# Four of the weight pieces before the recurrence, the others loaded and multiplied in its first 24 slots

## The chip, the cores and the metric

One core of a Trainium2 chip. The metric is device time in microseconds from one launch, the median of several runs. Engines are named as in the profile: PE (TensorE matmul), PEld (its weight load), DVE (VectorE), ACT (ScalarE), POOL (GpSimd), SP (SyncE, which only issues transfers here).

## The reference

The input `x` is 16 sequences of 512 steps of 512 features, `cond` is 16 x 512. Four layers, each added to `x`:

```
x = x + L0(x, cond, Wx, Wh, b)        # LSTM: a = x_t Wx + h Wh + b; c = f*c + i*g; h = o*tanh(c)
x = x + L1(x, cond, conv, Wp, Ws, ...) # causal conv whose taps are cond, two projections, a scan, y Wo + bo
x = x + L2(x, cond, base, w1, w2, ...) # v = gelu(layernorm(cond) w1 + b1) w2 + b2 -> x_a, x_b of rank 8;
                                       # x + x (base + x_a x_b^T)
x = x + L3(cond, x, W, alpha)          # gate = sigmoid(h Wg + z Wz + b); h = tanh(h*(1-alpha) + gate*z)
```

L0 and L3 are recurrences of 512 steps. L2's low-rank factors depend on `cond` alone: w2 is 512 x 8192, 16 MB, and its product is formed once.

## The kernel before

Every matmul is made of bf16 parts: a float32 weight is split into a high half (a cast) and a low half (weight minus high half), and three products of halves are added. Activations are split likewise.

**Set-up.** SyncE loads `small_params`, `cond`, the first chunk of `x` and then 15 pieces of 2 MB (`N_PIECES`, L317) into two buffers of `stage`. Pieces 0 to 5 are Wh, Wx, base with Wz, and the rest; for each, ACT casts (L465) and DVE subtracts (L826). Piece 6 is w1: PE multiplies it with the normed `cond` (L620), ACT applies gelu (L470). Pieces 7 to 14 are w2: ACT casts a quarter (L480), DVE subtracts (L839, `w2_low`), PE multiplies it (L633, L637), and after four quarters DVE adds the bias and splits the factor (L848 to L856, `low_rank_tile`). After that a transpose (L643), a memset (L864) and the split of the second factor (L866, L868). `setup_dve` then reaches `SETUP_DVE`: POOL makes the low half of the first `x` chunk (L343, `x_low`), PE opens its banks (L757, L758), ACT puts the biases into them (`preset`, L491), and the input products of the first step (L658) follow.

**The recurrence.** 36 chunks of 16 slots, a slot being one step of L0 and, six slots and three chunks later, one of L3. In a slot PE multiplies the state (`state_products`, L689 to L709), then `side_products` of the other layers, then the input products of the next slot. DVE transposes the gate sums (L1000, L1006), adds the two halves (L1003, L1009), forms the products and the new cell state (L1013, L1023), and after ACT's tanh (L539) the new state and its split (L1029, L1033, L1036). ACT resets the banks with the bias (L491) and applies sigmoid and tanh (L524, L525, L531). `side_work` (DVE), `conv_products` and casts (ACT), `conv_adds` and `low` (POOL) are the convolution, scan and splits of L1 and L2, put by hand at a slot of the chunk. They work on chunk c-1 in chunk c, so in chunk 0 there is nothing of it but the load, cast and low half of the next `x` chunk.

The order on each engine is the program's order; waits are on semaphores. The loops of slots are written out for the first six chunks, then run in a loop.

Of the kernel before, what the change touches and what calls it, by code (L numbers as in the profile page):

```python
# [5 lines left out]
B = 16  # L6
T = 512
D = 512
P = 128
KT = D // P  # L10
S = 16
# [9 lines left out]
R = 8  # L21
# [20 lines left out]
SETUP_DVE = DVE_LORA + 4 * KT + 2 * KT + 4  # L42
PE_HIDDEN = 2
K_DVE = 2
# [28 lines left out]
def lora_read(t):  # L73

    return DVE_LORA + (4 * t if t < KT else 2 * KT + 2 * t) + 2
# [5 lines left out]
def cond_resid_kernel(nc, xT, cond_row, small, pieces, outT):  # L81
# [6 lines left out]
    with ctx:  # L88
# [87 lines left out]
        w2_s = [conv_s, x2_s]  # L176
        hid_s = v_s[0][:, 0:2 * W1]
        lrt = stage[:, 2 * PIECE:2 * PIECE + KT * P]
# [9 lines left out]
        small_in, piece_in = sem("small_in"), [sem("piece_in_even"), sem("piece_in_odd")]  # L188
        piece_hi, piece_split = sem("piece_hi"), sem("piece_split")
# [115 lines left out]
        def _(sync):  # L305
# [3 lines left out]
            for n in range(N_PIECES):  # L309

                if 2 <= n < 8:
                    sync.wait_ge(piece_split, n - 1)
                elif n == 8:
                    sync.wait_ge(setup_pe, PE_HIDDEN)
                elif n > 8:
                    sync.wait_ge(w2_lo, KT * (n - 8))
                sync.dma_start(stage[:, (n % 2) * PIECE:(n % 2 + 1) * PIECE], pieces[n, :, :]).then_inc(piece_in[n % 2], 16)  # L317

            sync.wait_ge(x_split_lo, 2)
            sync.dma_start(x_in[:, :], xT[1, :, :]).then_inc(x_loaded, 16)  # L320
            sync.wait_ge(setup_dve, SETUP_DVE)

            def body(c, p):
                if has_l0(c):
                    if not (isinstance(c, int) and c == 0):
                        sync.wait_ge(win_done, KT * c)
                    sync.dma_start(x_res[:, :], xT[c, :, :]).then_inc(res_loaded, 16)
# [13 lines left out]
        def _(pool):  # L341
# [22 lines left out]
            pool.wait_ge(setup_dve, SETUP_DVE)  # L364
# [31 lines left out]

            def body(c, p):
                for s in range(S):
# [46 lines left out]
        def _(act):  # L445
# [6 lines left out]

            act.wait_ge(small_in, 32)
# [8 lines left out]

            for n, (dst, at) in enumerate(places):
# [21 lines left out]

            x_high(1, 0)
# [60 lines left out]

            def body(c, p):
                for s in range(S):
                    recurrences(c, p, s)  # L550
                    if s in (1, 3) and has_z(c, 1):
# [14 lines left out]
                    if s == 6 and has_mid(c):  # L566
                        if not (isinstance(c, int) and c == 1):
# [30 lines left out]
        def _(pe):  # L598
# [17 lines left out]
            pe.wait_ge(piece_in[0], 16 * 4)  # L616
            pe.wait_ge(setup_dve, DVE_AE)
            for it in range(KT):
                for k in range(KT):
                    ins = mm(p_p[:, 64 + it * B:64 + (it + 1) * B], stage[:, k * D + it * P:k * D + (it + 1) * P],  # L620
# [3 lines left out]
            pe.wait_ge(setup_dve, DVE_LORA)  # L624
            for t in range(2 * KT):
                if t >= 2:
                    pe.wait_ge(setup_dve, lora_read(t - 2))
                for k in range(KT):
# [500 lines left out]
```

## Time and profile before

| | us |
|---|---|
| median of 3 runs (3255.07 to 3256.26) | 3255.4 |
| the profiled execution | 3252.0 |
| its span, first to last instruction | 3249.9 |
| PE / DVE / ACT / POOL busy | 2880.3 / 2582.9 / 1708.7 / 1255.9 |
| granted TensorE clock, mean | 0.980 |

The page has six parts: busy time of each engine; the span in 40 slices of 81 us, the busy share of each in tenths; the transfer queues; the chain that ended last; the costliest groups; the transfers. Of the chain, PE has 60%, DVE 23%, ACT 8%. In the slices PE is at 1, 4, 8, 8, 8 tenths and then at 9 to the end, and the transfer engines are at 6 and 4 tenths in the first two and at nothing after.

### The profile page before, as it was taken

Reading aid. Unit: us, or ns where it says so; the run is one execution under the profiler, and the core shown is the slowest. Engines: PE = TensorE matmul, PEld = TensorE weight load, DVE = VectorE, ACT = ScalarE, POOL = GpSimd, SP = SyncE. Lnnn points to the kernel's source line nnn. Section 1 sums busy time; section 2 is a strip of 40 time slices with the busy share of each in tenths; the row PEclk is TensorE's granted clock in tenths of the full one; section 3 lists DMA queues with packets and bytes.
Section 4 is the critical chain, followed back from the end, with each engine's and each line's share of the span. In section 5 each row is a group of like instructions: output and inputs, shape, how many; then the busy total and the mean of one; then the engine's idle time right before and its main releaser. Section 6 shows DMA issues by size and latency. Waiting matters only on the chain.

```text
span 3249.9 us, 226869 instructions
## 1 busy us (share of the span) xinstructions
PE 2880.3 (89%) x102314; PEld 2152.5 (66%) x102314; DVE 2582.9 (79%) x7146; ACT 1708.7 (53%) x4791; POOL 1255.9 (39%) x1542
## 2 busy tenths in 40 slices
PE   1488999999999999999999999999999999999765
PEld 1355677777676777677667777766677767767553
DVE  4668888888888888888888888888888888888864
ACT  4446655555555555555555555555555555555532
POOL 0014434443443444434434444344344443443520
PEclk9999999999999999999999999999999999999875
DMA  6400000000000000000000000000000000000000
GB/s 265 152 17 17 17 18 24 24 18 24 18 24 19 24 25 24 18 24 24 18 18 25 24 25 18 24 23 20 18 24 25 24 18 24 18 25 18 17 16 15
DMA packets 17492, 98.61 MB, mean 30 GB/s; under 512 B 1840, under 2 KB 1840, under 8 KB 14528
## 3 DMA queue, kind: packets, MB, share of 16 engines
q1 hardware_dynamic: 16448, 83.51, 6.8%
q8 instruction: 799, 13.09, 1.6%
q14 instruction: 245, 2.01, 0.2%
HBM read 66.73 MB, written 16.78 MB: 26 GB/s over the span
## 4 chain that ended last, share of the span: by engine, by line
PE 60%; DVE 23%; ACT 8%; issue 6%; DMA 2%; DVEq 0%; POOL 0%; POOLq 0%; SPq 0%; ACTq 0%
PE p_fig L658 15%; PE p_fig L694 9%; PE p_fig L689 7%; PE p_m L723 5%; PE p_og L709 5%; PE p_og L666 5%; PE p_og L675 4%; PE p_og L700 4%; PE p_proj L606 4%; DVE gates_turned L1000 3%; DVE o_gate_turned L1006 2%; DVE p_c_pre_g L1023 2%; DVE states_split L1036 2%; DMA stage<-pieces_dram 2%; DVE fc_hl_ig_gz L1018 2%
## 5 line engine op out<-in xcount | busy, mean ns | idle before, releaser
L362 POOL TENSOR_TENSOR conv<-conv,conv_products 128x256 f32<-128x256 f32 x960 | 695.4, 738 | 1202.8 <-DVE o_gate_sums L1009 1113.6
L491 ACT ACTIVATE p_fig<-small_params 128x384 f32<-128x384 f32 x513 | 253.6, 494 | 924.5 <-DVE gates_turned L1000 917.5
L658 PE MATMUL p_fig<-wx_lo,x_split 128*32 128x384 bf16 x8192 | 427.8, 329 | 131.3 <-ACT p_fig L491 129.6
L1000 DVE STREAM_TRANSPOSE gates_turned<-p_fig 128x384 f32<-128x384 f32 x512 | 296.9, 580 | 248.2 <-PE p_fig L694 217.0
L694 PE MATMUL p_fig<-wh_hi,states_split 128*32 128x384 bf16 x8192 | 425.5, 327 | 24.9 <-DVE states_split L1036 23.8
L689 PE MATMUL p_fig<-wh_lo,states_split 128*32 128x384 bf16 x8192 | 426.2, 327 | 5.4 <-issue 1.4
L658 PE MATMUL p_fig<-wx_hi,x_split 128*32 128x384 bf16 x8192 | 422.6, 326 | 0.0
L509 ACT ACTIVATE conv_products<-stage,small_params 128x256 f32<-128x256 f32 x960 | 420.6, 497 | 0.0
L885 DVE SCALAR_TENSOR_TENSOR p_conv<-stage,small_params,p_conv 128x256 f32<-128x256 f32 x896 | 402.8, 477 | 0.0
L658 PEld LDWEIGHTS p_fig<-wx_lo,x_split 128*32 128x32 bf16 x8192 | 172.1, 96 | 290.4 <-ACT p_fig L491 169.5
L1036 DVE TENSOR_TENSOR states_split<-stage,states_split 128x128 bf16<-128x128 f32 (+1 forms) x566 | 294.6, 520 | 59.6
L694 PEld LDWEIGHTS p_fig<-wh_hi,states_split 128*32 128x32 bf16 x8192 | 208.2, 97 | 175.0 <-DVE states_split L1036 77.4
L658 PEld LDWEIGHTS p_fig<-wx_hi,x_split 128*32 128x32 bf16 x8192 | 220.1, 97 | 113.4 <-issue 0.9
L539 ACT ACTIVATE stage<-p_c_pre_g 128x128 f32<-128x128 f32 (+1 forms) x566 | 151.1, 267 | 264.1 <-DVE p_c_pre_g L1023 261.8
L1006 DVE STREAM_TRANSPOSE o_gate_turned<-p_og 128x256 f32<-128x256 f32 (+1 forms) x566 | 238.7, 422 | 60.3 <-PE p_og L709 58.8
L531 ACT ACTIVATE p_o_one_leak_gate<-o_gate_sums 128x128 f32<-128x128 f32 (+1 forms) x566 | 152.7, 270 | 239.7 <-DVE o_gate_sums L1009 237.5
L675 PE MATMUL p_og<-base_wz_lo,z_split 128*32 128x128 bf16 x8192 | 211.6, 225 | 47.1 <-ACT p_og L491 44.8
L689 PEld LDWEIGHTS p_fig<-wh_lo,states_split 128*32 128x32 bf16 x8192 | 189.3, 97 | 81.7 <-DVE states_split L1029 18.3
L709 PE MATMUL p_og<-wg_wp_ws_wo_lo,states_split 128*32 128x128 bf16 x8192 | 216.5, 225 | 28.8 <-DVE states_split L1036 25.6
L1023 DVE TENSOR_TENSOR p_c_pre_g<-fc_hl_ig_gz 128x128 f32<-128x128 f32 (+1 forms) x566 | 220.5, 390 | 19.3
L709 PE MATMUL p_og<-wg_wp_ws_wo_hi,states_split 128*32 128x128 bf16 x8192 | 222.4, 225 | 10.6 <-issue 9.8
L343 POOL TENSOR_TENSOR z_split<-stage,z_split 128x256 bf16<-128x256 f32 x128 | 87.8, 686 | 353.6 <-DVE p_c_pre_g L1023 352.2
(160 smaller groups left out, 6348.8 us busy)
## 6 DMA issues: line engine op xcount, KB each, us to landing
stage<-pieces_dram SPq DMA_DIRECT2D x15, 2048.0 KB, 8.3
x_in<-xT_dram SPq DMA_DIRECT2D x34, 512.0 KB, 3.2
x_res<-xT_dram SPq DMA_DIRECT2D x32, 512.0 KB, 3.7
out_dram<-stage SPq DMA_DIRECT2D x32, 512.0 KB, 2.9
small_params<-small_dram SPq DMA_DIRECT2D x1, 620.0 KB, 3.3
conv_products<-cond_dram SPq DMA_DIRECT2D x1, 32.0 KB, 3.2
```

Source lines behind the costliest of these rows:

```text
L362: nc.gpsimd.tensor_tensor(t, t, prod[:, (n % RING) * C:(n % RING + 1) * C], ALU.add).then_inc(conv_add, 1)
L509: ins = nc.scalar.activation(prod[:, (n % RING) * C:(n % RING + 1) * C], src, ACT.Identity, scale=w)
L658: mm(rows(p_a, j, 0, NA), x_stat(pn, k, sn), gates(wx, a, k, j, 0, NA), start=False, stop=False, skip_group_check=True)
L675: mm(rows(p_b, j, P, P), z_stat(q, k, t), wzs(a, k, j), start=False, stop=False, skip_group_check=True)
L689: mm(rows(p_a, j, 0, NA), hs[:, k * HS:k * HS + 2 * B], gates(wh, 1, k, j, 0, NA), start=False, stop=False, skip_group_check=True)
L694: ins = mm(rows(p_a, j, 0, NA), hs[:, k * HS + B:k * HS + 3 * B], gates(wh, 0, k, j, 0, NA), start=False, stop=k == KT - 1, skip_group_che ...
L709: ins = mm(rows(p_b, j, P, P), hs[:, (KT + k) * HS + at:(KT + k) * HS + at + 2 * B], wgs(a, k, j), start=False, stop=a == 0 and k == KT - ...
L885: ins = stt(tile(p_c if j < TAPS - 1 else conv, k), src, w, tile(p_c, k), ALU.mult, ALU.add)
L1000: nc.vector.transpose(tza[:, :], p_a[:, 0:NA]).then_inc(a_turn, 1)
L1006: nc.vector.transpose(tzb[:, lo * P:hi * P], p_b[:, lo * P:hi * P]).then_inc(b_turn, 1)
L1023: tt(cpg[:, lo * W1:hi * W1], mm_[:, lo * W1:hi * W1], mm_[:, (2 + lo) * W1:(2 + hi) * W1], ALU.add).then_inc(cp_new, 1)
L1036: tt(h_v[:, lo * KT:hi * KT, 2, :].rearrange("p (x k) b -> p x k b", k=KT), parts_at(h0_at, h3_at, lo, hi).rearrange("p x (k b) -> p x k b ...
```

## The change

Before the first slot only four pieces (Wh, Wx) are split. w1 is loaded behind piece 1 into the free part of `stage` and of `x_res`. The others come as 20 halves of 1 MB (`BG_ALL`): 16 of w2 (`BG_W2`), then 4 of base, Wz and the rest, through two buffers in `hist3` and `z3`, which the first chunks do not use. Half h is cast by ACT at the end of slot h+2, its low half is made by POOL in slot h+3 (before: DVE), its products by PE in slot h+4. DVE does the low-rank sums and splits at the start of slots 6 to 23. `w2_s` has four buffers for two. `x_high` of the first chunk is done before the pieces, and POOL's `x_low` no longer waits for the set-up.

```diff
-SETUP_DVE = DVE_LORA + 4 * KT + 2 * KT + 4
+SETUP_DVE = DVE_LORA + 1
+BG = 2048
+BG_W2 = 4 * KT
+BG_ALL = BG_W2 + 4
+BG_ACT, BG_POOL, BG_PE, BG_LORA = 2, 3, 4, 6
+PLACES = 4
+PLACED = PLACES + 4
-        w2_s = [conv_s, x2_s]
+        w2_s = [[z3_s[:, n * R * P:(n + 1) * R * P] for n in (2 * q, 2 * q + 1)] for q in range(2)]
+        w2_s += [[t[:, :] for t in conv_s], [t[:, :] for t in x2_s]]
+        bg = [hist3, z3]
...
@@ SyncE @@
+            for n in range(PLACES):
+                if n >= 2:
                     sync.wait_ge(piece_split, n - 1)
                 sync.dma_start(stage[:, (n % 2) * PIECE:(n % 2 + 1) * PIECE], pieces[n, :, :]).then_inc(piece_in[n % 2], 16)
+                if n == 1:
+                    sync.dma_start(stage[:, 2 * PIECE:2 * PIECE + (KT - 1) * D], pieces[6, :, 0:(KT - 1) * D]).then_inc(w1_in, 16)
+                    sync.dma_start(x_res[:, 0:D], pieces[6, :, (KT - 1) * D:KT * D]).then_inc(w1_in, 16)
             sync.wait_ge(x_split_lo, 2)
             sync.dma_start(x_in[:, :], xT[1, :, :]).then_inc(x_loaded, 16)
-            sync.wait_ge(setup_dve, SETUP_DVE)
+            sync.wait_ge(piece_split, PLACES)
+            for h in range(BG_ALL):
+                if 2 <= h < BG_W2 + 2:
+                    sync.wait_ge(w2_lo, 2 * (h - 1))
+                elif h >= BG_W2 + 2:
+                    sync.wait_ge(piece_split, PLACES + h - 1 - BG_W2)
...
+                sync.dma_start(bg[h % 2], src).then_inc(bg_in[h % 2], 16)
+                if h == 1:
+                    sync.wait_ge(setup_pe, PE_HIDDEN)
+                    sync.dma_start(x_res[:, :], xT[0, :, :]).then_inc(res_loaded, 16)
...
@@ POOL @@
-            pool.wait_ge(setup_dve, SETUP_DVE)
             x_low(1, 0, 0)
             x_low(1, 0, 1)
+            def background(h):
+                if h < BG_W2:
+                    for q in (2 * h, 2 * h + 1):
+                        pool.wait_ge(w2_hi, q + 1)
+                        low(w2_s[q % 4][1], w2_part(q), w2_s[q % 4][0], w2_lo)
+                else:
+                    pool.wait_ge(piece_hi, PLACES + h - BG_W2 + 1)
+                    dst, at = bg_place(h)
+                    low(dst[1][:, at:at + BG], bg[h % 2], dst[0][:, at:at + BG], piece_split)
                     if slot:
                         pool.wait_ge(cp_new, n + 1)
                     conv_adds(c, adds[1:])
+                    if isinstance(c, int) and 0 <= n - BG_POOL < BG_ALL:
+                        background(n - BG_POOL)
...
@@ ACT @@
+            x_high(1, 0)
             for n, (dst, at) in enumerate(places):
...
+            def background(h):
+                act.wait_ge(bg_in[h % 2], 16 * (h // 2 + 1))
+                if h < BG_W2:
+                    for q in (2 * h, 2 * h + 1):
+                        if q >= 4:
+                            act.wait_ge(w2_mm, q - 3)
+                        nc.scalar.activation(w2_s[q % 4][0], w2_part(q), ACT.Copy).then_inc(w2_hi, 1)
+                else:
+                    dst, at = bg_place(h)
+                    nc.scalar.activation(dst[0][:, at:at + BG], bg[h % 2], ACT.Copy).then_inc(piece_hi, 1)
             def body(c, p):
                 for s in range(S):
                     recurrences(c, p, s)
+                    if isinstance(c, int) and 0 <= S * c + s - BG_ACT < BG_ALL:
+                        background(S * c + s - BG_ACT)
...
@@ PE: background(h) is the old loop's body for quarters 2h and 2h + 1, turn_low_rank the four transposes @@
             def side_products(c, s):
+                h = S * c + s - BG_PE
+                if 0 <= h < BG_W2:
+                    background(h)
+                if h == BG_W2 + 1:
+                    turn_low_rank()
+                if (c, s) == (1, 9):
+                    pe.wait_ge(piece_split, PLACED)
+                    pe.wait_ge(lora_op, LORA_OPS)
...
@@ DVE: background(n), called at the START of slot n @@
+                t, odd = divmod(n - BG_LORA, 2)
+                if 0 <= t < 2 * KT and not odd:
+                    low_rank_sums(t)
+                if 0 <= t < KT and odd:
+                    low_rank_split(t)
+                if t == 2 * KT and not odd:
+                    dve.wait_ge(setup_pe, PE_HIDDEN + 1)
+                    lora(nc.vector.tensor_copy(lrb[0][:, :], p_p[:, :]))
+                if t == 2 * KT and odd:
+                    dve.wait_ge(lora_op, n_lora[0])
+                    lora(tt(lrb[1][:, :], p_p[:, :], lrb[0][:, :], ALU.subtract))
+                    dve.wait_ge(piece_split, PLACED)
+                    lora(nc.vector.tensor_copy(hist3[:, (2 * S - 1) * W1:2 * S * W1], par("cond")))
```

## Rows read from the trace of the kernel before

**Rows 1.** Chain of waits, 0 to 140 us: start us, us, engine, line.

```profile
by line: DMA stage<-pieces_dram 48.8%; DVE conv_lo L839 7.0%; ACT conv_hi L480 6.1%; PE p_proj L620 5.0%; DVE wh_lo L826 3.2%; DVE wx_lo L826 3.2%; DVE base_wz_lo L826 3.2%; ACT wh_hi L465 2.6%; ACT wx_hi L465 2.6%; ACT base_wz_hi L465 2.6%
...
133.65 2.27 POOL x_split L343 x2
```

**Rows 2.** Busy time by stretch: PE, PEld, DVE, ACT, POOL; clock; transfers.

```profile
44.70:133.70 89.00, 26.51 (x548) 23.96 (x549) 56.91 (x64) 43.04 (x40) 0.05 (x1) 1.00 0.61 234
...
156.19:241.61 85.42, 70.57 (x2446) 49.85 (x2436) 53.58 (x182) 37.03 (x128) 9.44 (x12) 1.00 0.05 16
```

**Rows 3.** Timeline of the set-up: start us, us, engine, line, operation [idle before].

```profile
38.80 4.42 DVE L826 TENSOR_TENSOR wx_lo<-stage,wx_hi 128x4096 bf16<-128x4096 f32 x1 [1.73 <-ACT wx_hi L465]
...
55.67 1.28 ACT L470 ACT_TABLE_LOAD   x1
...
69.03 0.77 ACT L470 ACTIVATE x<-p_proj,small_params 128x16 f32<-128x16 f32 x4 [12.08 <-PE p_proj L620]
...
70.06 0.23 DVE L832 TENSOR_TENSOR lora_v_hi<-x,lora_v_hi 128x64 bf16<-128x64 f32 x1
...
131.35 0.86 DVE L864 MEMSET stage<- 128x960 f32 x1 [1.51 <-PE p_proj L643]
...
133.72 0.48 PE L757 MATMUL p_fig<-wh_hi 128*128 128x384 bf16 x1 [2.71 <-DVE lora_b_lo L868]
...
134.50 0.49 ACT L491 ACTIVATE p_fig<-small_params 128x384 f32<-128x384 f32 x1 [6.64 <-PE p_og L758]
```

**Rows 4.** Timeline of one slot (14) of the first chunk.

```profile
205.22 0.58 DVE L1000 STREAM_TRANSPOSE gates_turned<-p_fig 128x384 f32<-128x384 f32 x1 [1.36 <-PE p_fig L694]
205.83 0.49 ACT L491 ACTIVATE p_fig<-small_params 128x384 f32<-128x384 f32 x1 [2.69 <-DVE gates_turned L1000]
205.83 0.36 DVE L1003 TENSOR_TENSOR fig_sums<-gates_turned 128x192 f32<-128x192 f32 x1
...
207.10 0.23 DVE L1023 TENSOR_TENSOR p_c_pre_g<-fc_hl_ig_gz 128x64 f32<-128x64 f32 x1
...
208.07 0.23 DVE L1036 TENSOR_TENSOR states_split<-stage,states_split 128x64 bf16<-128x64 f32 x1
...
208.79 0.82 PE L694 MATMUL p_fig<-wh_hi,states_split 128*32 128x384 bf16 x16
...
209.66 0.58 DVE L1000 STREAM_TRANSPOSE gates_turned<-p_fig 128x384 f32<-128x384 f32 x1 [1.36 <-PE p_fig L694]
```

**Rows 5.** Timeline of the first w2 quarters in the set-up.

```profile
69.67 1.07 ACT L480 ACTIVATE conv_hi<-stage 128x1024 bf16<-128x1024 f32 x1
...
70.62 1.07 ACT L480 ACTIVATE x_hi<-stage 128x1024 bf16<-128x1024 f32 x1
...
72.15 0.38 PE L633 MATMUL p_m<-lora_v_hi,conv_hi 128*128 128x32 bf16 x8 [3.15 <-DVE conv_lo L839]
```

**Rows 6.** Groups of POOL, shapes apart: busy us, mean ns | idle before.

```profile
L343 POOL TENSOR_TENSOR z_split<-stage,z_split 128x256 bf16<-128x256 f32 x128 | 87.8, 686 | 353.6 <-DVE p_c_pre_g L1023 352.2 <-DVE o_gate_sums L1009 1.4
```

**Rows 7.** Timeline of POOL and DVE, twice where both work at once.

```profile
198.59 2.28 POOL L343 TENSOR_TENSOR x_split<-x_in,x_split 128x512 bf16<-128x512 f32 x2 [62.67 <-DVE p_c_pre_g L1023]
...
199.07 0.76 DVE L1036 TENSOR_TENSOR states_split<-stage,states_split 128x64 bf16<-128x64 f32 x1
...
247.70 0.73 POOL L362 TENSOR_TENSOR conv<-conv,conv_products 128x256 f32<-128x256 f32 x1 [1.46 <-DVE o_gate_sums L1009]
...
248.03 0.48 DVE L1023 TENSOR_TENSOR p_c_pre_g<-fc_hl_ig_gz 128x64 f32<-128x64 f32 x1
```

**Rows 8.** Transfers of the page: count, KB each, us from issue to landing.

```profile
stage<-pieces_dram SPq DMA_DIRECT2D x15, 2048.0 KB, 8.3
x_in<-xT_dram SPq DMA_DIRECT2D x34, 512.0 KB, 3.2
x_res<-xT_dram SPq DMA_DIRECT2D x32, 512.0 KB, 3.7
```

**Rows 9.** Groups of ACT, shapes apart, from 139 to 242 us.

```profile
L509 ACT ACTIVATE conv_products<-stage,small_params 128x256 f32<-128x256 f32 x10 | 4.3, 498 | 0.0
```

More of the change, by code:

```diff
@@ L73, in lora_read @@
 def lora_read(t):
-    return DVE_LORA + (4 * t if t < KT else 2 * KT + 2 * t) + 2
+    return (4 * t if t < KT else 2 * KT + 2 * t) + 2
 N_PIECES = 7 + 2 * KT
@@ L566, in body @@
                     if s == 6 and has_mid(c):
-                        if not (isinstance(c, int) and c == 1):
+                        if isinstance(c, int) and c == 1:
+                            act.wait_ge(w2_mm, 2 * BG_W2)
+                        else:
                             act.wait_ge(proj_mm, c - 1)
@@ L619, in _, with background @@
                 for k in range(KT):
-                    ins = mm(p_p[:, 64 + it * B:64 + (it + 1) * B], stage[:, k * D + it * P:k * D + (it + 1) * P],
+                    ins = mm(p_p[:, 64 + it * B:64 + (it + 1) * B], w1_at(k, it),
                              ae[:, k * B:(k + 1) * B], start=k == 0, stop=k == KT - 1)
             ins.then_inc(setup_pe, 1)
[L624 to L628, printed above, removed]
-                    q = t * KT + k
+            def background(h):
+                t = h // 2
+                if h == 0:
+                    pe.wait_ge(setup_dve, DVE_LORA)
+                if h % 2 == 0 and t >= 2:
+                    pe.wait_ge(lora_op, lora_read(t - 2))
+                for q in (2 * h, 2 * h + 1):
+                    k = q % KT
                     pe.wait_ge(w2_hi, q + 1)
@@ L640, in _, with turn_low_rank @@
                     ins.then_inc(w2_mm, 1)
-            pe.wait_ge(setup_dve, lora_read(2 * KT - 1))
-            for t in range(KT):
-                ins = nc.tensor.transpose(p_p[:, t * P:(t + 1) * P], lrt[:, t * P:(t + 1) * P], par("ident"))
-            ins.then_inc(setup_pe, 1)
+            def turn_low_rank():
+                pe.wait_ge(lora_op, lora_read(2 * KT - 1))
+                for t in range(KT):
+                    ins = nc.tensor.transpose(p_p[:, t * P:(t + 1) * P], lrt[:, t * P:(t + 1) * P], par("ident"))
+                ins.then_inc(setup_pe, 1)
             def input_products(c, p, s, first):
@@ L833, in _, with lora, low_rank_sums @@
             assert n_setup[0] == DVE_LORA, n_setup[0]
[L835 to L841 removed]
+            setup(nc.vector.memset(win_of(1)[:, :, C:C + HALO], 0.0))
+            assert n_setup[0] == SETUP_DVE, n_setup[0]
+            settled()
+            n_lora = [0]
+            def lora(ins):
+                ins.then_inc(lora_op, 1)
+                n_lora[0] += 1
+            def low_rank_sums(t):
                 dve.wait_ge(w2_mm, KT * (t + 1))
[L844 removed]
+                dve.wait_ge(lora_op, n_lora[0])
                 b2 = sp[:, SMALL["b2"].start + t * R:SMALL["b2"].start + (t + 1) * R]
@@ L952, in side_work @@
             def side_work(c, p, s, place):
+                if place == START and isinstance(c, int) and c < 2:
+                    background(S * c + s)
                 if has_z(c):
```

94 lines of the change are left out of this document (36 added, 58 removed).

## The prediction

> **What bounds the kernel now.** I read the chain of waits over the first 140 us first. Nearly half of that stretch is the arrival of weight pieces [rows 1]; the rest is the casts, subtractions and small matmuls between them. In the table by stretch (its last edges are the starts of the transposes of slots 3 and 22), TensorE is busy 26.5 of the 89 us that I expect to go, and 70.6 of 85.4 us once the recurrence runs [rows 2]. The first opening matmul starts at 133.72 us, released by the last subtraction of the low-rank set-up [rows 3]. From there each of 512 steps hangs on the one before it. A slot (one step of the loop) of the first chunk takes 209.66 - 205.22 = 4.44 us [rows 4]. So set-up time is added to the span in full, and a slot that grows adds its growth in full. The profiled execution took 3252.0 us (span 3249.9); the median is 3255.4, 3.4 us more. I work out a difference on the profiled execution and apply it to the median.
>
> **What the change removes.** The recurrence now waits for four pieces, the hidden layer's split and one memset.
> - The fourth piece's subtraction ends at 38.80 + 4.42 = 43.22 us [rows 3]. The 1 MB of w1 is queued behind piece 1 and before piece 2. Piece 2 was not issued until the first subtraction ended, by when that MB is nearly in at the rate of the second DMA window, so I charge nothing; if it is not hidden, it delays pieces 2 and 3 by up to 2.5 us (0.5 x the 4.9 us worked out below). I keep +2.5 for the range.
> - The hidden layer's products and its gelu (0.77 us, after a table load of 1.28) [rows 3] now lie beside pieces 2 and 3 and behind the fourth cast, under the fourth subtraction of 4.42 us. Cost nothing; without that cover 2.05 us.
> - Behind 43.22: the cast of the hidden layer (the same length as the subtraction beside it, within 0.03), its subtraction of 0.23 and the memset of 0.86 [rows 3], with about 0.03 between: 44.6. The opening matmul starts 0.1 later, at 44.7. Gain: 133.72 - 44.7 = 89.0 us.
> - The first input products waited for POOL's low half of x until 133.65 + 2.27 = 135.92 [rows 1]. The bias copy they also need was done at 134.50 + 0.49 = 134.99 [rows 3]. The low half is now made in the first 12 us, so the bias copy is last: another 0.9 us.
> Sum of the gains: 89.9 us.
>
> **What it adds to slots 2 to 23.** Call C(n) the end of the L1023 addition of slot n (the new cell state). Per transfer of 1 MB, numbered h, SyncE issues when POOL has finished transfer h-2 (two buffers); ScalarE waits for it at the end of slot h+2 and makes two casts; POOL makes two subtractions after C(h+3); TensorE multiplies in slot h+4. ScalarE and TensorE run in order, so a late transfer holds the bias copy, sigmoid and tanh of the next slot, and all that the recurrence has.
>
> Prices. A cast of 128x1024 takes 1.07 and the next starts 0.95 after it: 2.0 for two [rows 5]. POOL's subtraction: 0.686 us for 256 columns [rows 6] and 1.14 for 512 (a pair in 2.28) [rows 7], so 1.77 ns a column, 2.05 us for 1024 and 3.86 for 2048. Bounds: 1.96 (the line through a conv addition's 0.73 and 1.14 [rows 7]) to 2.28 (twice 1.14); I take the like instruction's line. A 1 MB transfer has no row: 512 KB takes 3.2 to 3.7 us and 2 MB takes 8.3 [rows 8]. On a line between 3.2 and 8.3, 1 MB takes 4.9; I take that, with 4.4 and 5.4 as near ends and 3.2 and 8.3 as the far ones.
>
> The Trainium skill ("DMA: Bandwidth & Descriptors", section on bandwidth) lists 6.15 us for 1 MB from memory on another queue kind. Its fitted line (anatomy section) gives an estimate of 4.4. By the former the loop below is 1.25 us longer and the forecast about 3221; by the latter about 3205. No row here shows 1 MB.
>
> The loop. From C(n-1): POOL starts 0.15 later and ends both subtractions at +4.4 (0.1 between them). SyncE issues at +4.5, the transfer lands at +9.4, ScalarE's casts end at +11.4, and from the bias copy to the next C takes 207.33 - 205.83 = 1.5 us [rows 4]: C(n+1) = C(n-1) + 12.9. Two slots per 12.9 us are 6.45 a slot where there were 4.5. Both halves of the buffer do the same, one slot apart.
>
> The lock. A DVE instruction with two SBUF inputs that meets a POOL subtraction ends only when POOL's does: L1036 takes 0.76 instead of 0.23 while POOL is in the first of two 1.14 us instructions, and L1023 takes 0.48 and ends at 248.51 where POOL ends at 248.43 [rows 4, 7]. With POOL at work from C+0.15 to C+4.4, L1036 ends at C+2.3 instead of C+0.97. TensorE's second half of the state products, which now starts 0.72 after L1036's start, then starts at C+2.35; the transpose follows 0.87 later [rows 4], and its 0.58 ends at C+3.8; L1003 waits for the second subtraction and ends at C+4.4; and 207.33 - 206.19 = 1.1 us are left to the next C [rows 4]. So no slot with POOL's subtractions can be under about 5.5 us. That is inside 12.9 for two, so it costs only the first time.
>
> TensorE's 32 products a slot take about 1.1 us (eight in 0.38 [rows 5], four such groups a slot that overlap a little; 1.5 at most). They lie while it waits for ScalarE; without that cover 16 x 1.1 = 18 us. The low-rank sums on DVE (about 0.8 us) lie in its wait for TensorE.
>
> The sum, along the even slots. C(4) = C(3) + 5.5. Then nine loops to C(22): 9 x 12.9 = 116.1. Together 121.6, where the old kernel took 85.4 for slots 3 to 22 [rows 2]: +36.2. What else stands on ScalarE behind a stalled cast is no longer hidden: the next x's cast in slot 11 (1.07 like the casts above) and the conv products of slots 17 and 21 (two and four at 0.5) [rows 9]: +4.1. The last two loops have one cast and one subtraction of 2048 columns, a little shorter: -0.6. In slot 23 DVE waits for the last weights: POOL has three conv additions of 0.73 [rows 7] and 3.86 behind C(22), ending at C(22) + 6.25. The new C(23) is 2.1 later (the old transposes to C: 207.33 - 205.22 [rows 4]), less or more a tap: 8.4 to 9.4 against 4.5, +4.5. Sum of the costs: 44.2 us.
>
> Net: 44.2 - 89.9 = -45.7. On the profiled execution 3206.3; on the median 3209.7, say 3210. The transfers of x that stood behind the set-up on SyncE now stand behind all 20 background transfers: chunk 2's load leaves at about slot 21 and is cast in slot 27, so it costs nothing.
>
> **Rivals.**
> - The arrival is hidden, and only the lock binds: a 1 MB transfer lands in about 3.2 us, like the 512 KB rows [rows 8], and POOL's subtractions are at the short end. Nineteen slots of 5.5 are 104.5, +19.1; with slot 23 +23.6. Net -66.3: 3189. For: transfers overlap nothing. Against: 2 MB took 8.3 every time. Chance 0.14.
> - A 1 MB transfer lands like a 2 MB one, 8.3 [rows 8]: loop 16.3, 5.5 + 9 x 16.3 = 152.2, +66.8, with the extras of 8.0 net -15.1: 3240. For: half rows with a gap between them. Against: 512 KB in 3.2. Chance 0.09.
> - Slower: the lock falls into the serial part. If POOL drops behind the slots, its subtractions run while L1003 and L1023 want to start, and each waits a whole 2.05 us in each slot. The loop is 12.9 + 4 x 2.05 = 21.1, so 5.5 + 9 x 21.1 = 195.4, +110.0, with extras +118.0: net +28.1, 3284. It decides from the point where the 19 slots average 4.5 + (89.9 - 8.0) / 19 = 8.8 us. For: the rows show a full wait [rows 7]. Against: after a stalled cast POOL has long been done. Chance 0.07. The Trainium skill ("SBUF — State Buffer", section "Who interferes with whom") says the shared port pair is an exclusive lock for the whole instruction, not a split; by that rule this rival needs only bad timing, and the trace agrees (0.76 for 0.23).
>
> **How the numbers follow.** The forecast has 0.70. Its own range: transfers 4.4 to 5.4 give 4.5 us either way over nine loops, subtractions 1.96 to 2.28 give -1.6 to +4.1, the w1 MB +2.5, the extras of 8 us may be half or half as much again: 3197 to 3224. The range takes in the fast rival and most of the way to the slow transfer: 3188 to 3238, which leaves out about 2 in 10. A difference of 0.2% (6.5 us) is what a measurement here can tell from none. Faster: the forecast, the fast rival and most of the slow-transfer case, 0.90. The same: 0.03, a piece of that case. Slower: 0.07.
>
> **What would show it.** The opening matmul near 44.7 us, and ScalarE idle before the casts of nearly every slot from 4 to 21, released by a transfer, some 1 to 3 us each; slots in pairs of about 12.9 us; transfers of 1 MB landing near 4.9; L1036 about 1.5 us long; the slots past 24 as before. It is wrong if ScalarE never waits for a transfer (then 3189), if the slots average over 8.8 us, or if slots after 24 differ.

## The result and the profile after

The changed kernel takes 3214.2 us (median of 4 runs, 3210.8 to 3217.0) where the kernel before takes 3255.8 beside it: ratio 0.9871 (95% interval 0.9853 to 0.9888). The forecast was 3210. The page of the changed kernel (span; busy time of each engine; transfers with KB each and us from issue to landing):

```profile
span 3207.6 us, 226889 instructions
...
PE 2889.9 (90%) x102314; PEld 2157.9 (67%) x102314; DVE 2573.6 (80%) x7112; ACT 1705.7 (53%) x4793; POOL 1340.3 (42%) x1578
...
stage<-pieces_dram SPq DMA_DIRECT2D x20, 1024.0 KB, 5.1
...
stage<-pieces_dram SPq DMA_DIRECT2D x4, 2048.0 KB, 10.2
```

POOL has 84 us more work than before, which are the low halves that DVE made before. The row of 1 MB, missing in [rows 8], now exists: 5.1 us, where 4.9 was drawn between its neighbours.

**The gain.** Timeline of the set-up after, the counterpart of [rows 3]:

```profile
39.27 4.42 DVE L888 TENSOR_TENSOR wx_lo<-stage,wx_hi 128x4096 bf16<-128x4096 f32 x1 [1.99 <-ACT wx_hi L511]
...
40.55 0.77 ACT L516 ACTIVATE x<-p_proj,small_params 128x16 f32<-128x16 f32 x4
...
44.21 0.86 DVE L897 MEMSET stage<- 128x960 f32 x1
...
45.21 0.48 PE L819 MATMUL p_fig<-wh_hi 128*128 128x384 bf16 x1 [18.16 <-DVE stage L897]
...
51.91 0.58 DVE L1072 STREAM_TRANSPOSE gates_turned<-p_fig 128x384 f32<-128x384 f32 x1 [6.85 <-PE p_fig L748]
```

The gelu of the hidden layer does lie under the fourth subtraction, and the memset releases the opening matmul at 45.21 (predicted 44.7). Slot 0's transpose starts at 51.91; before, it started at 141.62, which is the left edge of this stretch of the kernel before (columns as in [rows 2]; the edges are the transposes of slots 0 and 24):

```profile
141.62:250.78 109.16, 89.51 (x3082) 62.70 (x3073) 68.04 (x231) 48.81 (x164) 15.35 (x19) 1.00 0.04 13
```

Gain: 141.62 - 51.91 = 89.7 us, predicted 89.9.

**The cost.** The same stretch after, then slots 3 to 22 of it, then eight microseconds in slots 4 and 5:

```profile
51.91:215.94 164.03, 119.57 (x3598) 82.31 (x3589) 116.77 (x258) 86.62 (x200) 99.32 (x55) 0.93 0.36 125
66.76:197.38 130.62, 97.58 (x2963) 68.18 (x2954) 98.68 (x208) 70.98 (x158) 85.73 (x47) 0.93 0.45 155
...
76.00:78.00 2.00, 1.47 (x52) 0.80 (x45) 1.06 (x2) 0.00 (x0) 2.00 (x2) 1.00 0.80 332
78.00:80.00 2.00, 1.23 (x52) 0.95 (x41) 1.68 (x4) 1.48 (x2) 1.05 (x1) 1.00 0.00 0
80.00:82.00 2.00, 1.39 (x30) 0.88 (x34) 0.52 (x2) 1.76 (x7) 0.00 (x0) 0.83 0.91 266
82.00:84.00 2.00, 2.00 (x52) 1.40 (x48) 1.70 (x3) 0.17 (x1) 1.96 (x1) 0.50 0.64 266
```

Slots 0 to 24 take 164.0 where they took 109.2: a cost of 54.9, predicted 44.2. So slot 24 starts 34.8 us earlier than before, and from there the slots have their old length (4.54 in both traces). The last four rows show a thing that was not in the forecast: after TensorE had worked 1.47, 1.23 and 1.39 us of three times two, the granted clock stands at its lower level (0.50, 1.2 GHz). Before, it was 1.00 over the whole stretch; after, 23.9 us of slots 0 to 24 stand at 0.50.

Pieces of the chain of waits from 44 to 216 us (start us, us, what):

```profile
73.38 5.12 DMA stage<-pieces_dram
78.52 2.00 ACT z_split L587 x2
80.53 0.38 ACT p_fig L523
82.04 4.24 POOL z_split L372 x2
86.30 6.06 DMA stage<-pieces_dram
92.38 2.00 ACT z_split L587 x2
...
94.82 2.65 PE p_fig L712 x32
...
117.72 2.04 issue
...
123.56 2.24 issue
...
126.42 1.28 PE p_fig L743 x16
...
204.85 4.07 POOL wg_wp_ws_wo_lo L372
...
210.99 2.75 PE p_fig L712 x31
```

The first six lines are the loop as it was forecast: a transfer, two casts, the bias copy and the path to the new cell state (1.1 us of it in pieces not shown), two subtractions, and 12.9 us after the first the next transfer (86.30 - 73.38). That one takes 6.06; the six slots 4 to 9 together take 39.7, which is 13.2 for two, where 12.9 was said. The three PE pieces shown (94.82, 126.42, 210.99) lie in stretches at the lower clock. Waits of ACT, then of PE, from 52 to 210 us (line waited for: us in total, times, longest):

```profile
ACT z_split L587 <- DMA stage<-pieces_dram: 19.9, 7, 4.1
ACT conv_hi L587 <- DMA stage<-pieces_dram: 16.7, 7, 4.0
...
ACT base_wz_hi L590 <- DMA stage<-pieces_dram: 3.9, 2, 3.2
ACT wg_wp_ws_wo_hi L590 <- DMA stage<-pieces_dram: 3.9, 2, 3.0
...
PE p_og L754 <- issue: 2.3, 2, 1.2
PE p_og L720 <- issue: 2.2, 1, 2.2
PE p_fig L748 <- issue: 2.0, 1, 2.0
```

ACT waits for 18 of the 20 pieces, 2.5 us each. PE stops for 7.6 us in all (two smaller rows, 1.1 us together, are not shown) on "issue": no engine and no transfer that its waits name holds it. The last section looks at what does. And the timeline, at the places where the rest went:

```profile
69.62 1.72 DVE L1108 TENSOR_TENSOR states_split<-stage,states_split 128x64 bf16<-128x64 f32 x1
...
81.90 1.51 PE L712 MATMUL p_fig<-wx_hi,x_split 128*32 128x384 bf16 x16
...
117.38 0.34 PE L748 MATMUL p_fig<-wh_hi,states_split 128*32 128x384 bf16 x1 [0.32 <-DVE states_split L1108]
119.76 0.83 PE L748 MATMUL p_fig<-wh_hi,states_split 128*32 128x384 bf16 x15 [2.04 <-issue]
...
122.52 0.82 PE L712 MATMUL p_fig<-wx_hi,x_split 128*32 128x384 bf16 x16
...
186.66 4.07 POOL L372 TENSOR_TENSOR base_wz_lo<-stage,base_wz_hi 128x2048 bf16<-128x2048 f32 x1 [1.96 <-DVE p_c_pre_g L1095]
...
187.28 3.53 DVE L1108 TENSOR_TENSOR states_split<-stage,states_split 128x64 bf16<-128x64 f32 x1
...
198.00 3.26 DVE L1075 TENSOR_TENSOR fig_sums<-gates_turned 128x192 f32<-128x192 f32 x1
...
204.85 4.06 POOL L372 TENSOR_TENSOR wg_wp_ws_wo_lo<-stage,wg_wp_ws_wo_hi 128x2048 bf16<-128x2048 f32 x1
...
208.94 0.20 DVE L939 COPY stage<-small_params 128x64 f32<-128x64 f32 x1 [4.72 <-POOL wg_wp_ws_wo_lo L372]
```

L1108 (L1036 of [rows 4, 7]) takes 1.72 beside two subtractions of 2.1 us, and 3.53 beside one of 4.07: it ends at 190.81, POOL at 190.73. The same 16 products at L712 take 1.51 at the lower clock and 0.82 at the full one. At 117.38 one product of a group runs, and the other 15 come 2 us later.

### The profile page after: what moved, and what is told of

It reads as the page before. It is cut to its first block, busy times and chain, and to the rows that moved or that the text cites. A ratio compares the mean times of both kernels' runs of the same rounds, so it can differ in the third digit from the quotient of the medians.

```text
span 3207.6 us, 226889 instructions
## 1 busy us (share of the span) xinstructions
PE 2889.9 (90%) x102314; PEld 2157.9 (67%) x102314; DVE 2573.6 (80%) x7112; ACT 1705.7 (53%) x4793; POOL 1340.3 (42%) x1578
## 4 chain that ended last, share of the span: by engine, by line
PE 60%; DVE 22%; ACT 8%; issue 6%; DMA 2%; POOL 1%; DVEq 0%; POOLq 0%; SPq 0%; ACTq 0%
PE p_fig L712 15%; PE p_fig L748 9%; PE p_fig L743 7%; PE p_m L777 6%; PE p_og L763 5%; PE p_og L720 5%; PE p_og L729 4%; PE p_og L754 4%; PE p_proj L654 4%; DVE gates_turned L1072 3%; DVE states_split L1108 2%; DVE o_gate_turned L1078 2%; DVE p_c_pre_g L1095 2%; DMA stage<-pieces_dram 2%; DVE fc_hl_ig_gz L1090 2%
## 5 line engine op out<-in xcount | busy, mean ns | idle before, releaser
L712 PE MATMUL p_fig<-wx_lo,x_split 128*32 128x384 bf16 x8192 | 429.2, 330 | 126.9 <-ACT p_fig L523 126.2
L712 PE MATMUL p_fig<-wx_hi,x_split 128*32 128x384 bf16 x8192 | 425.2, 328 | 0.0
L1108 DVE TENSOR_TENSOR states_split<-stage,states_split 128x128 bf16<-128x128 f32 (+1 forms) x566 | 319.7, 565 | 64.3 <-DVE stage L1105 6.3
L712 PEld LDWEIGHTS p_fig<-wx_lo,x_split 128*32 128x32 bf16 x8192 | 171.8, 96 | 285.6 <-ACT p_fig L523 163.2
L372 POOL TENSOR_TENSOR z_split<-stage,z_split 128x256 bf16<-128x256 f32 (+1 forms) x144 | 121.7, 847 | 428.5 <-DVE p_c_pre_g L1095 425.7
L712 PEld LDWEIGHTS p_fig<-wx_hi,x_split 128*32 128x32 bf16 x8192 | 220.6, 97 | 114.8 <-issue 0.6
L729 PE MATMUL p_og<-base_wz_lo,z_split 128*32 128x128 bf16 x8192 | 212.7, 225 | 47.8 <-ACT p_og L523 44.7
L763 PE MATMUL p_og<-wg_wp_ws_wo_lo,states_split 128*32 128x128 bf16 x8192 | 216.2, 225 | 27.2 <-DVE states_split L1108 24.5
L1095 DVE TENSOR_TENSOR p_c_pre_g<-fc_hl_ig_gz 128x128 f32<-128x128 f32 (+1 forms) x566 | 215.8, 381 | 19.5
## 6 DMA issues: line engine op xcount, KB each, us to landing
stage<-pieces_dram SPq DMA_DIRECT2D x4, 2048.0 KB, 10.2
```

Source lines behind the costliest of these rows:

```text
L712: mm(rows(p_a, j, 0, NA), x_stat(pn, k, sn), gates(wx, a, k, j, 0, NA), start=False, stop=False, skip_group_check=True)
L729: mm(rows(p_b, j, P, P), z_stat(q, k, t), wzs(a, k, j), start=False, stop=False, skip_group_check=True)
L763: ins = mm(rows(p_b, j, P, P), hs[:, (KT + k) * HS + at:(KT + k) * HS + at + 2 * B], wgs(a, k, j), start=False, stop=a == 0 and k == KT - ...
L1095: tt(cpg[:, lo * W1:hi * W1], mm_[:, lo * W1:hi * W1], mm_[:, (2 + lo) * W1:(2 + hi) * W1], ALU.add).then_inc(cp_new, 1)
L1108: tt(h_v[:, lo * KT:hi * KT, 2, :].rearrange("p (x k) b -> p x k b", k=KT), parts_at(h0_at, h3_at, lo, hi).rearrange("p x (k b) -> p x k b ...
```

## The experiments

The kernel before took 3255.8 to 3302.1 us on the chips of the five sessions, so whole times are compared inside a session only. Between sessions I compare the lengths of slots 3 to 22, 22 to 24 and 0 to 24, read off the transposes of the traces.

| | median us (before beside it) | ratio, 95% interval | 3-22 | 22-24 | 0-24 |
|---|---|---|---|---|---|
| before | 3255.8 | | 85.4 | 9.2 | 109.2 |
| changed | 3214.2 (3255.8) | 0.9871, 0.9853-0.9888 | 130.6 | 18.6 | 164.0 |
| again | 3253.1 (3300.3) | 0.9860, 0.9840-0.9879 | 130.9 | 20.1 | 165.8 |
| short_loads | 3244.7 (3300.3) | 0.9836, 0.9814-0.9859 | 119.0 | 17.0 | 150.8 |
| split_lows | 3259.0 (3300.3) | 0.9869, 0.9848-0.9889 | 135.4 | 17.3 | 167.5 |
| two_slots_earlier | 3255.2 (3300.3) | 0.9857, 0.9835-0.9879 | 131.8 | 9.2 | 158.3 |
| dve_lows | 3237.6 (3285.9) | 0.9869, 0.9836-0.9902 | 125.2 | 12.2 | 152.2 |
| three_buffers | 3239.8 (3285.9) | 0.9865, 0.9839-0.9891 | 131.5 | 18.8 | 165.1 |
| late_split | 3245.1 (3285.9) | 0.9869, 0.9846-0.9893 | 128.1 | 19.8 | 162.8 |
| late_copy | 3249.1 (3285.9) | 0.9890, 0.9868-0.9911 | 131.1 | 16.7 | 162.6 |
| four_slices | 3269.6 (3302.1) | 0.9891, 0.9860-0.9923 | 133.7 | 19.0 | 167.6 |
| pool_all | 3253.4 (3302.1) | 0.9856, 0.9834-0.9878 | 127.7 | 9.6 | 154.6 |
| dve_all | 3245.1 (3302.1) | 0.9831, 0.9808-0.9855 | 120.7 | 9.6 | 146.5 |
| dve_all_sliced | 3227.8 (3284.3) | 0.9818, 0.9795-0.9840 | 116.4 | 9.6 | 142.2 |

**again**: the changed kernel, as it is, in the second session.

> The changed kernel itself, once more, for a second trace. In the first one the lead over the kernel before was 89.7 us at slot 0, 34.8 us at slot 24, and grew to 41.8 us by slot 511, in slots that the change does not touch. If that growth belongs to the change, the lead again grows by about 7 us after slot 24 and the median is again near 3214. If it is drift from one execution to the next, the lead stays near 35 us after slot 24, or moves another way, by up to about 7 us. Slots 3 to 22 again take about 130 us in both cases.

Its slots come within 2 us of the first trace, so a difference under 2 us in 0-24 says nothing here. Whether the lead grows after slot 24 it can't tell: the one trace of the kernel before is from another session.

**short_loads**: are the arrivals the price? An eighth of each half is loaded; the rest of the buffer keeps what it had, so the factors and the late weights are not the reference's. All casts, subtractions and products stay.

```diff
-                sync.dma_start(bg[h % 2], src).then_inc(bg_in[h % 2], 16)
+                sync.dma_start(bg[h % 2][:, 0:256], src[:, 0:256]).then_inc(bg_in[h % 2], 16)
```

> Each background transfer brings only the first 256 of its 2048 columns (128 KB instead of 1 MB); casts, subtractions and products go on over the whole buffer, which holds old weights there, so the low-rank factors and the last weights are not the reference's. My theory (two buffers: POOL's subtractions, transfer, casts, then the next cell state, about 13.5 us for two slots): the landing falls from 5.1 to about 2.3 us, ScalarE hardly waits for a transfer, the lock binds at 5.6 to 6 us a slot, and slots 3 to 22 fall from 130 to about 110 us: 3194. Rival, the slots are set by POOL's subtractions and the lock, or by TensorE's added products: slots stay at about 6.8 and the time at 3214 within 4.

128 KB land in 2.1 us, ACT's waits for pieces fall from 44.4 to 7.2 us, and slots 0-24 fall by 13 to 15; slots 3-22 take 119, where about 110 was expected. The arrivals are paid, but less than a third of the cost goes with them: beneath lies another floor. Not all of the 13 to 15 is the arrivals' own, either: PE has no stop on "issue" here, and only 10.2 us stand at the lower clock, not 23.9. Plain slots take 5.4 to 5.7 (the 5.5 of the lock), those with a low-rank split 7.1. Why, its timeline shows:

```profile
86.49 2.13 POOL L372 TENSOR_TENSOR x_lo<-stage,x_hi 128x1024 bf16<-128x1024 f32 x1
...
86.53 2.17 DVE L921 CAST lora_a_hi<-x 128x128 bf16<-128x128 f32 x1
```

A cast with one input waits for POOL like an addition with two. The forecast had put the split in DVE's idle time at its bare length.

**split_lows**: the lock lasts as long as one POOL instruction. Each subtraction is cut into pieces of 512 columns.

```diff
...
-                        low(w2_s[q % 4][1], w2_part(q), w2_s[q % 4][0], w2_lo)
+                        for at in range(0, R * P, 512):
+                            cut = slice(at, at + 512)
+                            low(w2_s[q % 4][1][:, cut], w2_part(q)[:, cut], w2_s[q % 4][0][:, cut], w2_lo)
...
```

> POOL's background subtractions are cut into instructions of 512 columns (two for 1024, four for 2048); the same work and the same result. My theory: a DVE instruction with two SBUF inputs waits only to the end of the 512 columns, so L1108 takes at most 1.3 us instead of 1.6 to 3.5 and L1075 at most 1.3 instead of 2.1 and 3.3 in slots 19 to 22 (-6 us there), while POOL needs 0.3 us more for a transfer (+2.4 us over the loops): 3210. Rival, the lock does not matter beside the transfer loop: only the added POOL time shows, 3214 to 3217.

Missed. L1108 takes 0.62, but several DVE instructions of a slot now wait one after the other, and POOL takes 4.6 us for what took 4.24; slots come in pairs of 8.0 and some 6. That POOL's longer work, which ends the loop, loses what the shorter waits give would fit (0.36 over nine loops is 3.2, and slots 0-24 are 1.7 to 3.5 longer); the two are not shown apart.

**two_slots_earlier**: the last wait. All background work moves two slots ahead, the copy too, now in slot 21, where POOL's last subtraction is done before it.

```diff
-BG_ACT, BG_POOL, BG_PE, BG_LORA = 2, 3, 4, 6
+BG_ACT, BG_POOL, BG_PE, BG_LORA = 0, 1, 2, 4
```

> All background work stands two slots earlier (ScalarE from slot 0, POOL 1, TensorE 2, DVE's sums 4); the same work and result. My theory: the number of stalled slots stays 18, but the last four transfers leave slots 20 and 21, where ScalarE has four conv products behind the cast (2 us each) and POOL three conv additions before the subtraction (2.2 us): -6 to -9 us, 3206. Rival, what costs is the wait per transfer whatever stands beside it: 3214 within 2.

Slots 22 to 24 are back at 9.2 and slots 0 to 3 grow by 2.5: 5.7 to 7.5 us less in 0-24, at the lower end of what was expected. The copy no longer waits (it starts at 196.01, POOL's last subtraction ends at 195.40). In the whole time the difference to "again" (2 us up) is within the spread.

**dve_lows**: without the lock. DVE makes the low halves, as it did before; POOL's longer subtraction leaves the loop with the lock.

```diff
+                        tt(w2_s[q % 4][1], w2_part(q), w2_s[q % 4][0], ALU.subtract).then_inc(w2_lo, 1)
...
+                    tt(dst[1][:, at:at + BG], bg[h % 2], dst[0][:, at:at + BG], ALU.subtract).then_inc(piece_split, 1)
```

> All 40 background subtractions are made by DVE at the start of slot h+4 instead of by POOL in slot h+3; same work and result. Times are told from the trace, as the first transposes of slots 3, 22 and 24, since whole executions drift by more than 5 us after slot 24. My theory, that POOL's subtractions hold up DVE (the lock) and stand in the transfer loop: no L1108 or L1075 above 0.4 us; two subtractions of 1.22 us add 2.4 us to DVE's start of a slot, of which 1.3 lie in its wait for TensorE; loop 3.5 (to the end of the subtractions) + 0.1 + 5.1 + 2.0 + 1.5 = 12.2 for two slots against 13.6: slots 3 to 22 in 116 to 122 us, not 131. Rival, the lock is hidden beside the transfers and DVE's added 2.4 us come on top: 131 or more.

The group of w2's subtractions in it (busy us, mean ns), which are now on the engine that the recurrence needs:

```profile
L929 DVE TENSOR_TENSOR z_split<-stage,z_split 128x1024 bf16<-128x1024 f32 x16 | 19.4, 1253 | 0.0
```

1.25 us where POOL takes 2.13, and the split of the state is back at 0.26 on the mean: 12 to 14 us less in slots 0-24. In slots 3-22 the gain (5.5) is smaller than expected (125.2, not 116 to 122); 6.4 or more comes in 22-24, where nothing of POOL's is waited for. PE's stops on "issue" are 11.5 us there, not 7.6.

**three_buffers**: a third buffer (two half buffers, `conv` and `prod`) for the first 13 halves, so that a transfer may be two subtractions ahead.

```diff
+        use = [h % 3 if h < 13 else (h + 1) % 2 for h in range(BG_ALL)]
...
+                if use[h] == 2:
+                    sync.dma_start(conv[:, :], src[:, 0:R * P]).then_inc(bg_in[2], 16)
+                    sync.dma_start(prod[:, 0:R * P], src[:, R * P:]).then_inc(bg_in[2], 16)
...
```

> The first 13 transfers rotate over three buffers (the third in the free conv and conv_products, as two transfers of 512 KB), so each leaves one slot earlier; same work and result. My theory: up to slot 14 ScalarE no longer waits for a landing, and the slots go to the lock's floor, 5.4 to 5.7 and 7.1 where the low-rank split's cast meets a POOL subtraction, as in the run with short transfers: slots 5 to 14 in 57 us instead of 64, slots 3 to 22 about 123. Rival, the transfers themselves are late (rate, not latency): slots as with two buffers, 64 and 131.

From slot 5 to 14 it takes 60.6 where the changed kernel takes 62.7 and 64.4: less of a gain than expected (57). PE's stops in slots 6 and 7 are 5.1 us here. More was lost by my own list, which gives half 13 the buffer that half 12 has just taken: its transfer starts only when 12 has been subtracted, and slot 16 takes 14.8. The total says nothing on the buffer.

**late_split**: the first factor's splits wait until after slot 24, so that no cast of L921 meets POOL.

```diff
...
-                if 0 <= t < KT and odd:
-                    low_rank_split(t)
+                if 24 <= n < 24 + KT:
+                    low_rank_split(n - 24)
```

> The split of the first low-rank factor (a cast and a subtraction a tile, before in slots 7, 9, 11, 13) waits until slots 24 to 27, when POOL has no background work; same work and result. The cast took 2.2 us instead of 0.2 where it met a POOL subtraction. My theory: with two buffers the transfer loop binds in those slots, so only 0 to -3 us. Rival, the cast is on the path in all four slots: -7 us.

2.5 us less in slots 3-22, inside the expected 0 to 3 and hardly more than the spread: the casts can't be on the path in all four slots.

**late_copy**: the copy that waits for the last subtraction moves from slot 23 to slot 28; nothing else moves.

```diff
...
-                    dve.wait_ge(piece_split, PLACED)
-                    lora(nc.vector.tensor_copy(hist3[:, (2 * S - 1) * W1:2 * S * W1], par("cond")))
+                if n == 28:
+                    dve.wait_ge(piece_split, PLACED)
+                    nc.vector.tensor_copy(hist3[:, (2 * S - 1) * W1:2 * S * W1], par("cond")).then_inc(lora_op, 1)
...
```

> The copy of cond into the state history, and with it DVE's wait for the last background subtraction, moves from slot 23 to slot 28; same work and result. My theory: the lock takes the wait's place, since POOL's last subtraction of 4.1 us still runs to 6.3 us behind the cell state of slot 22, and the sums of slot 23 (L1075) need the port until then: the 12.5 us from transpose 22 to 23 turn into about 8, but the cell state of slot 23 comes only 2 us earlier, so slots 22 to 24 go from 18.6 to 20.1 down to 16.5 to 18. Rival, the wait alone costs it: 13.5 or less.

Slots 22-24 still take 16.7, as the theory of the lock said (16.5 to 18), not 13.5. Its timeline:

```profile
205.79 4.07 POOL L372 TENSOR_TENSOR wg_wp_ws_wo_lo<-stage,wg_wp_ws_wo_hi 128x2048 bf16<-128x2048 f32 x1
...
206.47 3.61 DVE L1077 TENSOR_TENSOR fig_sums<-gates_turned 128x192 f32<-128x192 f32 x1
```

The wait of 4.72 is gone, and the addition behind it is held 3.2 us by the same subtraction.

**four_slices**: TensorE's stops. short_loads had none; so each half goes as four transfers with rows of 2 KB.

```diff
-                sync.dma_start(bg[h % 2], src).then_inc(bg_in[h % 2], 16)
+                for i in range(0, BG, 512):
+                    sync.dma_start(bg[h % 2][:, i:i + 512], src[:, i:i + 512]).then_inc(bg_in[h % 2], 16)
...
```

> Each background transfer of 1 MB is issued as four of 256 KB into the same buffer (rows of 2 KB instead of 8 KB); same bytes, work and result. In the traces TensorE stops for 1 to 2.4 us in the middle of a row of products with nothing to wait for (issue), 6 to 8 us in slots 0 to 24 with 1 MB transfers and none with 128 KB ones; one 16 KB packet of the instruction queue lies in the same 2 us as a 1 MB transfer. Theory: the packets of 8 KB keep the instruction packet back; with 2 KB packets the stops fall under 2 us in all. Rival: it is the bytes in flight, whatever the packet; they stay at 5 us or more. In both cases slots 3 to 22 stay within 6 us of 131, since landing and subtractions are as before.

No stop on "issue" is left, but the slots are no shorter (167.6): ACT's waits for pieces grow from 44.4 to 52.1. Slots 10 to 12, in which the changed kernel has its two longest stops, take 24.3 without them, 24.7 and 22.3 with. So either the stops cost nothing, or the later landing of the last of four transfers takes what they gave; the run doesn't tell these apart.

**pool_all**: two_slots_earlier, three buffers (with a list that doesn't collide), late splits and late copy together, the lows on POOL. **dve_all**: the same with the lows on DVE and the copy in its place. They differ in

```diff
...
-                    if isinstance(c, int) and 0 <= n - BG_POOL < BG_ALL:
-                        background(n - BG_POOL)
+                        tt(w2_s[q % 4][1], w2_part(q), w2_s[q % 4][0], ALU.subtract).then_inc(w2_lo, 1)
...
```

> The changes that helped, together, POOL still making the subtractions: all background two slots earlier, three buffers (with the last in order: 12, 13, 14 in buffers 0, 1, 2), the split of the first factor in slots 24 to 27, the copy in slot 28; same work and result. My theory: the lock's floor of 5.5 to 5.7 us in 18 to 20 slots, and no wait for landings or for the last subtraction: slots 0 to 24 in 138 to 148 us instead of 164 to 166, some 20 us off the whole. Rival, that the transfers' rate binds (20 MB at what the rows show, 1 MB in 5.1 us, one at a time: 102 us for 20) or TensorE's stops grow: 155 or more.

> The same as with POOL, but DVE makes the subtractions at the start of slot h+2 and there is no lock. My theory: DVE's added 2.4 us leave 5.5 us a slot, 6.3 in every other slot for the low-rank sums: slots 0 to 24 in 142 to 150 us. Rival, ScalarE's casts (2.0 us of each slot and a wait for them by DVE) bind: 152 or more, no better than DVE's subtractions with two buffers.

In both, ACT waits for pieces under 6 us: three buffers hide the arrivals. dve_all's 146.5 is as expected; pool_all's 154.6 misses its 138 to 148 and comes near its rival, that PE's stops grow (155 or more). Between the two lie 8 us, in the slots (8.1) and in the medians (8.3): that is what POOL's subtractions cost over DVE's once the arrivals are out of the way. How much of it is the lock and how much POOL's longer subtraction (2.13 for 1.22) is not separated. What both keep are PE's stops: 15.3 us in pool_all, 14.7 in dve_all, twice those of the changed kernel.

**dve_all_sliced**: dve_all with every transfer in rows of 2 KB.

```diff
...
-                    sync.dma_start(bg[use[h]], src).then_inc(bg_in[use[h]], 16)
+                    for i in range(0, BG, 512):
+                        sync.dma_start(bg[use[h]][:, i:i + 512], src[:, i:i + 512]).then_inc(bg_in[use[h]], 16)
...
```

> The last kernel (DVE's subtractions, two slots earlier, three buffers, late split), with each background MB issued as four transfers of 256 KB, which took TensorE's stops away in the kernel with two buffers; same work and result. Theory: ScalarE no longer waits for landings here, so TensorE's 14.7 us of stops were on the path in part: slots 0 to 24 in 132 to 140 us instead of 146.5. Rival: the stops lay beside ScalarE's and DVE's work: 144 or more. On the whole time against the kernel before: about 0.981 by the first, 0.983 by the second.

Between theory and rival: 142.2. The stops fall to 9.5 us only, of which the largest row is

```profile
PE p_og L765 <- issue: 4.5, 4, 1.7
```

So it is not the length of the rows alone. This version has the lowest ratio to the kernel before, 0.9818 (0.9795 to 0.9840), an interval that overlaps dve_all's, and is 22 to 24 us under the changed kernel in slots 0-24; the two were not timed in one session.

## Why the prediction came out right, step by step

**The gain** came as forecast: 89.7 for 89.9 (88.5 for 89.0 up to the opening matmul, 1.2 for 0.9 behind it). The hidden layer, the hidden MB of w1 and the bias copy as the last release all show.

**The mechanism of the cost** was right: ACT waits for nearly every piece, the chain runs through transfer, casts, path and subtractions, and slots go by twos. Both rivals that turn on the arrival are out (5.1 us for 1 MB, not 3.2 or 8.3). The Trainium skill ("DMA: Bandwidth & Descriptors") has 6.15 for another kind of queue in its section on bandwidth, and the line of its anatomy section gives an estimate of 4.4; the trace lies between. The slower rival is out as well: the serial additions L1075 and L1095 meet POOL now and then, but the 19 slots average 6.9, and only 18, 20 and 22 exceed 8.8.

**The size of the cost** was 10.7 us short. By stretches, predicted and measured:

| slots | predicted | measured | what the difference is |
|---|---|---|---|
| 0 to 3 | 14.6 | 14.9 | in slot 2, not followed up |
| 3 | 5.5 | 5.5 | the lock, as worked out |
| 4 to 9 | 38.7 | 39.7 | the loop, 13.2 for 12.9 |
| 10 to 12 | 20.4 | 24.7 | on the chain: PE's two stops, 2.04 and 2.24, and some 1.3 of the lower clock in slot 11 (again, with like stops at the full clock: 22.3) |
| 13 to 17 | 33.3 | 31.8 | slot 17's two conv products fall into slot 18 |
| 18 to 21 | 27.2 | 28.9 | those two products, the lower clock in slot 18, and subtractions of 2048 columns that hold DVE in slot 20 |
| 22 to 24 | 13.7 | 18.6 | the same hold in slot 22, and the lower clock in slot 23 |

The steps that failed in size: "the last two loops have one cast and one subtraction of 2048 columns, a little shorter: -0.6". Only POOL's sum was looked at. Beside one instruction of 4.07 us a DVE instruction of the recurrence takes 2.10 to 3.53 (L1108 3.53 and L1075 2.10 in slot 20, L1075 3.26 in slot 22), where it takes 1.6 beside two of 2.1. By the Trainium skill ("SBUF — State Buffer", "Who interferes with whom") the port pair is locked for a whole instruction, which is what these ends show; the forecast had used that for slot 3 and not for slots 20 and 22. And "ending at C(22) + 6.25 ... +4.5": the wait ended where it was said (C(22) is 202.64, the copy starts at 208.94), but slot 22, which was counted at its old length, was itself held by 2.9 (L1075 takes 3.26, not 0.36). late_copy shows that one term stands in for the other; two_slots_earlier takes both away (9.4 to 10.9 us less in 22-24, paid with 2.5 in slots 0-3).

Two things had no term: PE's stops on "issue" and the lower clock. The clock of slots 0-24 averages 0.93, so at most 0.07 x 164 = 11.5 us of full-clock work was lost. The chain bounds what of it was paid: of PE's 29.3 us on it, 13.4 lie at the lower clock, and by 0.82 for 1.51 they would have been some 6 us shorter (an estimate; another path may stand just behind). Slot 23 shows that it is paid. Here it is in the changed kernel, in "again" and in two_slots_earlier (columns as in [rows 2]):

```profile
209.83:215.94 6.11, 4.95 (x114) 3.20 (x117) 3.45 (x12) 2.78 (x9) 3.00 (x3) 0.72 0.01 3
209.53:216.89 7.36, 6.21 (x115) 3.63 (x119) 3.44 (x12) 2.78 (x9) 3.00 (x3) 0.54 0.01 2
206.41:211.03 4.62, 3.85 (x142) 2.52 (x132) 3.45 (x10) 2.78 (x9) 2.99 (x4) 1.00 0.02 4
```

At the full clock the slot has its old length (4.62), at mean clocks of 0.72 and 0.54 it is 1.5 and 2.7 us longer. Of the stops, 4.3 us are on the chain. With the hold of DVE in slot 22 (2.9) these terms come to some 13 us, more than the 10.7 that was short: they overlap in part, and the cast of slot 11, counted at 1.07, was hidden (ACT is idle for 2.19 behind it). short_loads (mean clock 0.97, no stops) loses less to both and waits less as well: no run changes either of them alone.

**After slot 24** the span gained 7.5 us more (34.8 at slot 24, 3249.9 - 3207.6 = 42.3 at the end), with the same instructions. That made up for much of the cost's miss, and it is luck that the total came within 5 us: on the profiled execution (3210.8 us, where 3206.3 was worked out) the error is 10.9 at slot 24, less 7.5 after it, and 1.1 around the span. Over all 13 pairs of medians the gain beyond slot 24 is -1.7 to 13.5 us, 5.5 on average, counted from the one trace of the kernel before; no experiment here told a cause from differences between executions. It stays open.

**What the cost is made of**, by the runs: arrivals, with the stops and the lower clock that go with them, 13 to 15 us (short_loads); POOL's subtractions, the lock and their length together, 12 to 14 (dve_lows); the end 6 to 7.5 (two_slots_earlier). They overlap: dve_lows takes away the wait at the end as well, and one wait hides another. dve_all takes away most of all three and is 17 to 19 us better, not 31 to 36. dve_all_sliced is still 33 us over the old slots. It has 49 us of subtractions on DVE (1.22 us for most), part of them in DVE's waits, and PE's stops and a mean clock of 0.96; their shares were not measured.

## What to carry to other kernels

Work moved beside a serial loop sets a floor to the loop's step: its own path (transfer, cast, subtraction, buffer free again) divided by the number of buffers. Beneath that lies a second floor, from instructions that hold up the loop's own: reckon both. One long instruction holds one of the loop's for nearly its own length (3.53 beside 4.07), and several short ones hold several in turn (split_lows). When one wait is taken away, look who is held by the same thing next (late_copy). And make a forecast's sum up to a point in the trace that later noise can't reach, here slot 24.

## What the hardware showed that was not expected

- TensorE stands still for up to 2.2 us (3.1 in dve_all), once in the middle of a group of products, on "issue", in slots in which pieces of 1 MB arrive (7.6 us in 20 slots, 15.3 in pool_all). With 256 KB pieces in four_slices, and 128 KB in short_loads, there is none; with 256 KB in dve_all_sliced there are 9.5 us. It most likely waits for its instructions. The trace has packets of 16 KB on an instruction queue, one every 5 to 6 us (29 in slots 0 to 24). For the stop at 117.72, the stretch from 117.4 to 118.4 (packets, MB, share of 16 engines):

```profile
q8 instruction: 1, 0.02, 5.5%
```

  That packet ends at 118.34 and TensorE goes on at 119.76; the next ends at 124.42 and TensorE goes on at 125.80. In all runs that have stops, each of the 70 stops over 0.4 us ends 1.0 to 1.6 us after such a packet. Why these packets come late, and only in some runs, is not shown; no experiment moved them alone.
- The granted clock falls to the lower level after a short partial idleness in mid-kernel (0.50 from 82 to 84 us), and with it a group of 16 products goes from 0.82 to 1.51. In slot 23 of two traces this makes the slot 1.5 and 2.7 us longer.
- A DVE cast from float32 to bf16 with a single input meets POOL's lock as well (2.17 us for L921 beside 2.13; 0.22 in dve_lows, where POOL has no such subtraction).
- POOL's subtraction of 1024 columns takes 2.13 us and of 2048 4.07 (2.05 and 3.86 were drawn from 256 and 512).
